# Second edge layer of a four-layer graph network: where the edge messages are turned

**Profiler page.** How to read it: one execution, slowest core, us unless ns; L and a number is a source line. 1 busy time by engine, 2 the same in 40 slices (tenths; PEclk the granted TensorE clock), 3 DMA queues, 4 the chain that set the end, 5 groups by cost and what they waited for, 6 DMA issues and landing times. The chain is left out here.

```text
span 6270.3 us, 115627 instructions
## 1 busy us (share of the span) xinstructions
PE 4618.0 (74%) x22351; PEld 2962.8 (47%) x22351; DVE 4234.9 (68%) x13899; ACT 3505.2 (56%) x8824; POOL 3406.1 (54%) x3543
## 2 busy tenths in 40 slices
PE   5777888888799997999997888788877774222222
PEld 2224555555444443666665666566655553222221
DVE  5667888888788887777776888788845553222222
ACT  6995666666699997565564555455544442111110
POOL 0004666666644443444443666566655555777777
PEclk9998999999999998999998888778878886555555
DMA  0002333333334343555554777566655553222222
GB/s 17 0 0 73 103 103 102 106 103 103 97 94 96 93 96 79 133 140 144 141 140 123 197 193 197 149 161 164 160 130 136 141 141 88 59 64 65 66 67 59
DMA packets 1144861, 677.32 MB, mean 108 GB/s; under 512 B 898421, under 2 KB 1096833, under 8 KB 1144744
## 3 DMA queue, kind: packets, MB, share of 16 engines
q1 hardware_dynamic: 1031784, 527.07, 31.0%
q0 software_dynamic: 112960, 148.99, 11.1%
HBM read 445.59 MB, written 232.61 MB: 108 GB/s over the span
## 5 line engine op out<-in xcount | busy, mean ns | idle before, releaser
L722 POOL DMA_INDIRECT xs<-t,idx x1176 | 1110.1, 944 | 942.9 <-DMA idx<-at 560.4
L722 POOL DMA_INDIRECT xs<-c,idx x784 | 762.8, 973 | 451.5 <-issue 227.3
L1195 PE MATMUL bank<-ident,msg 128*96 128x128 f32 (+1 forms) x1568 | 298.2, 323 | 825.7 <-ACT msg L990 736.7
L1493 DVE TENSOR_TENSOR_SCAN aggT<-goes,aggT,bank 96x512 f32<-96x512 f16 (+1 forms) x490 | 621.1, 1268 | 260.4 <-PE bank L1148 112.7
L1039 PE MATMUL bank<-cols,before 128*128 128x384 f32 x1756 | 746.6, 528 | 17.3 <-DVE wu_out L1332 14.1
L990 ACT ACTIVATE msg<-xs,now 128x96 f32<-128x96 f32 x784 | 225.6, 364 | 941.5 <-DMA xs<-c,idx 615.3
L1206 PE MATMUL bank<-w,aggT 96*128 96x96 f32 (+1 forms) x3136 | 565.4, 340 | 233.8 <-DVE aggT L1493 233.7
L1195 PEld LDWEIGHTS bank<-ident,msg 128*96 128x96 f32 (+1 forms) x1568 | 215.4, 159 | 980.1 <-ACT msg L990 613.6
L1206 PEld LDWEIGHTS bank<-w,aggT 96*128 96x128 f32 (+1 forms) x3136 | 521.7, 251 | 277.2 <-issue 194.4
L722 POOL DMA_INDIRECT xd<-in_x_dram,idx x392 | 373.3, 952 | 397.8 <-DVE xn L1563 230.2
L1668 DVE SCALAR_TENSOR_TENSOR y<-bank,now,rows 128x96 f32<-128x96 f32 x392 | 97.3, 311 | 717.7 <-PE bank L1206 717.7
(11 more groups left out here) (232 smaller groups left out, 11047.1 us busy)
## 6 DMA issues: line engine op xcount, KB each, us to landing
t<-xn SPq DMA_DIRECT2D x294, 192.0 KB, 2.2
xd<-t SPq DMA_DIRECT2D x294, 192.0 KB, 3.6
goes<-goes_d SPq DMA_DIRECT2D x392, 128.0 KB, 3.3
xd<-in_x_dram SPq DMA_DIRECT2D x196, 192.0 KB, 2.4
t<-xo SPq DMA_DIRECT2D x196, 192.0 KB
hd<-t SPq DMA_DIRECT2D x196, 192.0 KB
hs<-t SPq DMA_DIRECT2D x196, 192.0 KB
out_dram<-oo SPq DMA_DIRECT2D x196, 192.0 KB
```

The source lines that it names most:

```text
L722: nc.gpsimd.indirect_dma_start(out=into, out_offset=None, in_=table, in_offset=bass.IndirectOffsetOnAxis(ap=indices, axis=0)).then_inc(don ...
L1195: ins = nc.tensor.transpose(bank[g.at(2)][0:m, c * P:(c + 1) * P], msg[:, g.at(2), c, 0:m], ident[:])
L1493: nc.vector.tensor_tensor_scan(aggT[0:m, s, :], goes[0:m, s, 0:GE], source(g), aggT[0:m, before, GE - 1:GE], ALU.mult, ALU.add)\
```

**Starting point.**

| what | before |
|---|---|
| time, median of 3 runs (lowest to highest) | 6277.82 us (6273.39 to 6284.81) |
| profiled execution: its own time, its span | 6272.14 us, 6270.3 us |
| busy over the span: TensorE, its weight loads, VectorE, ScalarE, GpSimd | 74%, 47%, 68%, 56%, 54% |
| stretch 2800 to 3000 us, inside the second edge layer: TensorE, VectorE, ScalarE, GpSimd busy | 187.51, 156.68, 118.98, 82.31 of 200 us |
| granted TensorE clock in that stretch (1.00 is the 2.4 GHz level) | 1.00 |
| one round there, by two starts of ScalarE's first row norms (2999.85 and 3008.86 us) | 9.01 us |

**Computes.**

```python
def _L1_gnn_ref(h, Wm1, bm1, Wm2, bm2, Wu1, bu1, Wu2, bu2, drop_mask, src, dst):
    e = jnp.concatenate([h[src], h[dst]], axis=-1)
    e = jax.nn.relu(e @ Wm1 + bm1) @ Wm2 + bm2
    e = e * drop_mask
    m = jax.ops.segment_sum(e, dst, num_segments=n)
    z = jnp.concatenate([h, m], axis=-1)
    return jax.nn.relu(z @ Wu1 + bu1) @ Wu2 + bu2

h = jnp.maximum(_layernorm(x, axis=-1), 0.0)
x = x + _L1_gnn_ref(h, ..., edge_attr_96, src, dst)      # drop_mask = edge_attr_96, 50000 x 96
```

**Change tried.** TensorE no longer makes the messages tile by tile with the edges on the partitions; one product makes them with the features on the partitions, in bank 2. The drop rows are turned by TensorE in place of the masked messages, at lag 1 and at another place in its round, and ScalarE copies them from bank 5 to `tanh_g`. VectorE multiplies the messages by this copy, and its scan reads the result from `msgT` in place of bank 5. The stages' order and what they wait for change with it:

```diff
--- before.py
+++ after.py
@@ -365,7 +365,7 @@
         more("attr", (EG - 1) % 3, 16)
         e0["root"] = Count(sem("root_e0"))
         e1 = Phase(EG, dict(mx=1, norm_s=1, norm=1, tr_s=1, tr=1, evac_s=1, evac=1, hid=1, act=1, tok=1, msg=1, seg=1,
-                            agg=1, z=1, g=1, u=1, xr=1, zh=1, gh=1, uh=1, fin_h=1), dict(edge_slots, h_out=(3, 1, 1), x_in=(6, 1, 1), res=(6, 1, 1)))
+                            gate=1, agg=1, z=1, g=1, u=1, xr=1, zh=1, gh=1, uh=1, fin_h=1), dict(edge_slots, h_out=(3, 1, 1), x_in=(6, 1, 1), res=(6, 1, 1)))
         more("attr", (EG - 1) % 3, 16)
         e1["root"] = Count(sem("root_e1"))
         nd = Phase(NG, dict(my=1, norm=1, t1=1, r1=1, z1=1, g1=1, u1=1, x1=1),
@@ -563,7 +563,7 @@
                     if ph is e0:
                         need(sp, ph["tr_s"], g.j - 2)
                     else:
-                        need(sp, ph["msg"], g.j - 2)
+                        need(sp, ph["seg"], g.j - 2)
                     sp.sem_inc(sp_turn, 1)
                     first = g.j * GE
                     if is_last_group(g, EG):
@@ -940,6 +940,11 @@
                     nc.scalar.activation(m1[0:D, g.at(2), :], bank[2][0:D, :], ACT.Relu, bias=bias[:, 3:4])\
                         .then_inc(ph["act"].sem, 1)
 
+                def drop_copy(g):
+                    need(act, ph["seg"], g.j + 1)
+                    need(act, ph["msg"], g.j - 1)
+                    nc.scalar.activation(tanh_g[:, g.at(2), :], bank[5][0:D, :], ACT.Copy).then_inc(ph["gate"].sem, 1)
+
                 def home_act(g):
                     need(act, ph["zh"], g.j + 1)
                     need(act, ph["uh"], g.j - 1)
@@ -965,7 +970,7 @@
                     pipelined(act, EG, [(evac_d, 1), (update_act, 3), (hidden, 1), (edge_y, 4), (half_gate, 1),
                                         (norms, 0), (evac_s, 0)])
                 else:
-                    pipelined(act, EG, [(update_act, 4), (hidden, 2), (home_act, 1), (norms, 0), (evac_s, 0)])
+                    pipelined(act, EG, [(update_act, 4), (hidden, 2), (drop_copy, 2), (home_act, 1), (norms, 0), (evac_s, 0)])
 
             for k, ph in enumerate(conv):
                 def rows_in(g):
@@ -1136,16 +1141,13 @@
                         products(bank[4][0:D, :], mw2[:], m1[:, g.at(2), :], ph["tok"])
                         return
                     need(pe, ph["act"], g.j + 1)
+                    products(bank[2][0:D, :], wm2[:], m1[:, g.at(2), :], ph["tok"])
+
+                def turn_drop(g):
+                    need(pe, ph["attr"][g.at(3)], attr_landed(g))
+                    need(pe, ph["gate"], g.j)
                     for c in range(G):
-                        ins = nc.tensor.matmul(tok(bank[2])[:, c, :], m1[:, g.at(2), c * P:(c + 1) * P], wm2[:],
-                                               start=True, stop=True)
-                    ins.then_inc(ph["tok"].sem, 1)
-
-                def turn_messages(g):
-                    need(pe, ph["msg"], g.j + 1)
-                    need(pe, ph["agg"], g.j)
-                    for c in range(G):
-                        ins = nc.tensor.transpose(bank[5][0:D, c * P:(c + 1) * P], msg[:, g.at(2), c, 0:D], ident[:])
+                        ins = nc.tensor.transpose(bank[5][0:D, c * P:(c + 1) * P], drop[:, g.at(3), c, :], ident[:])
                     ins.then_inc(ph["seg"].sem, 1)
 
                 def upd_z(g):
@@ -1180,8 +1182,8 @@
                 if first:
                     pipelined(pe, EG, [(hid, 1), (upd_u, 3), (messages, 1), (upd_z, 2), (tr, 0)])
                 else:
-                    pipelined(pe, EG, [(upd_z, 4), (hid, 2), (turn_messages, 3), (home_z, 1), (upd_u, 4), (messages, 2),
-                                       (home_u, 1), (tr, 0)])
+                    pipelined(pe, EG, [(upd_z, 4), (hid, 2), (home_z, 1), (upd_u, 4), (messages, 2),
+                                       (home_u, 1), (turn_drop, 1), (tr, 0)])
                     need(pe, ph["fin_h"], EG)
                 need(pe, ph["xr"], EG)
 
@@ -1540,11 +1542,11 @@
 
                 def times_drop(g):
                     need(dve, ph["tok"], g.j + 1)
-                    need(dve, ph["attr"][g.at(3)], attr_landed(g))
+                    need(dve, ph["gate"], g.j + 1)
                     dve.sem_inc(dve_turn, 1)
-                    need(dve, ph["seg"], g.j - 1)
-                    nc.vector.tensor_tensor(msg[:, g.at(2), :, 0:D], tok(bank[2]),
-                                            drop[:, g.at(3), :, :], ALU.mult).then_inc(ph["msg"].sem, 1)
+                    need(dve, ph["agg"], g.j - 1)
+                    nc.vector.tensor_tensor(msgT[:, g.at(2), :], bank[2][0:D, :], tanh_g[:, g.at(2), :], ALU.mult)\
+                        .then_inc(ph["msg"].sem, 1)
 
                 def new_y(g):
                     need(dve, ph["u"], g.j + 1)
@@ -1604,7 +1606,7 @@
                     stages = [(new_y, 4), (edge_moments, 0), (moments_y, 4), (times_g(ph), 5), (times_gate, 2), (new_x, 5),
                               (sums, 2), (with_b, 0), (of_round, 0, EG + 4)]
                 else:
-                    sums = sums_of(ph, lambda g: bank[5][0:D, :], ph["seg"], D, ph["z"])
+                    sums = sums_of(ph, lambda g: msgT[:, g.at(2), :], ph["msg"], D, ph["z"])
                     stages = [(spread, 2), (times_drop, 3), (home_x, 2), (new_x, 5), (edge_moments, 0), (of_round, 0), (sums, 3)]
                 pipelined(dve, EG, stages)
                 need(dve, ph["z"], EG)
```

**Estimate beforehand.** A loop through TensorE and ScalarE was taken as the limit: the home activation starts at 1.06 + 0.58 + 0.48 = 2.12 us, not 2.36, saving 0.24 us in each of 98 rounds, 23 us, hence 6256 us, between 6240 and 6277.

**Outcome.** Run time stayed within half a per cent, down by 0.37%.

The changed kernel took 6254.38 us (median of six runs, 6237.44 to 6261.89) beside 6275.6 us for the kernel before on the same chip: a ratio of 0.9963, 95% interval 0.995 to 0.9976, or 21 us less. In a later set of five runs it took 6244.65 us beside 6274.98 us, ratio 0.9952 (0.9938 to 0.9965).

The account below looks back on a forecast made before the run.

Parts of the forecast that it names:

- a loop through two engines: TensorE and ScalarE: hidden layer, home product, home activation, eight norms, turn and next round's products set the round.
- The sum of the start: ScalarE's home activation: 1.06, 0.58 and 0.48 us make its start 2.12 us, a gain of 0.24 us a round.
- The strongest way to the other side: ScalarE's copy takes 0.8 us without overlap: start 2.54 us, about 6296 us; slower by over 0.2% had chance 0.07.
- TensorE's wait for the norms: At the turn of the second rows TensorE waits 0.56 us a round for ScalarE, 42.0 us in 75 rounds.
- Its wait for the turned messages: On VectorE: this wait is off the loop and goes away with the change; no size given.
- The wider multiply: On VectorE: the multiply of the messages fits in that engine's slack; no size given.
- The forecast of the layer: Second edge layer: a gain of 0.24 us a round over 98 rounds, 23 us.

Follow-up runs that it names:

- the fastest kernel: Changed kernel with ScalarE's copy in its idle gap and TensorE's turn of the second rows moved behind the next round's product of the summed rows: 6189.92 us, ratio 0.9871.

**Why the prediction was right.**

The prediction was 6256 us, in a range of 6240 to 6277 us; measured were 6254.38 us, beside 6275.6 us for the kernel before, and 6244.65 us in a second set. The main cause is the start of ScalarE's home activation in each round of the second edge layer. It fell from 2.36 to 2.12 us behind the second hidden product, because the transposes that stood ahead of the home product were moved elsewhere. Each of 98 rounds became 0.24 us shorter (9.01 to 8.77 us) and the layer ended 24.0 us sooner.

- **The limit is a loop through two engines.** The prediction read, from TensorE's one wait for ScalarE's norms, that the round is set by a chain that closes on itself (hidden product, home product, home activation, norms, turn of the second rows, next round's products), and not by TensorE's 94% of busy time. Shown: 0.22 us more work for TensorE in each round of the changed kernel cost nothing (6245.91 us beside 6244.65 us), while one copy more on ScalarE, ahead of the home activation, lengthened the round by 0.48 us and the time to 6296.85 us. The rival, that TensorE's work sets the pace, expected the reverse in both.
- **The gain is the place of the turn, not the new layout.** With the turn put back ahead of the home product, all else as changed, the kernel took 6280.15 us, no better than before (ratio 1.0002, 0.9993 to 1.001), and the home activation started at 2.36 us again. With the turn alone moved behind the home product in the old kernel, it took 6233.59 us, and the layer ended 17.8 us sooner than in the changed kernel.
- **The sum of the start.** The estimate was 1.06 us from the second hidden product to the hidden activation, 0.58 us for it and 0.48 us for the new copy; the trace has 1.06, 0.58 and 0.48. The copy was priced by its step to the next operation and not by its duration of 0.58 us, and that step decides between 0.24 and 0.14 us a round. The Trainium skill (ScalarE: Activation LUTs, section "What ACT_TABLE_LOAD costs") says that back-to-back activations overlap by about 93 ns; the trace agrees, with a copy of 0.58 us that pushes the next start by 0.48 us.
- **The copy is what the change paid.** The turn left its place ahead of the home product, worth 0.44 us a round (9.01 to 8.57 us with the turn alone moved), but the copy came into the loop, and 0.24 us remained. With the copy moved into ScalarE's idle time at the end of its round, the changed kernel took 6231.35 us and its round 8.57 us, as without a copy.
- **The strongest way to the other side did not come.** It had the copy at 0.8 us, a figure that no row gave, and without overlap, which made 6296 us. The copy took 581 ns in the mean where the like of it before took 578 ns.
- **One term was mis-sized, without effect.** The prediction took TensorE's wait for the norms as 0.56 us a round, as listed. From start to start it was 0.71 us, as two rows of the kernel before show:

```profile
3001.72 0.60 PE L1106 MATMUL bank<-ident,hs 128*96 128x128 f32 x4
...
3002.87 0.64 PE L1112 MATMUL bank<-ident,hd 128*96 128x128 f32 x4 [0.55 <-ACT hd L823]
```

  The second starts 1.15 us behind the first, and four transposes take 0.44 us (the step from the turned drop rows to the first rows in the changed kernel). With this turn moved behind the next round's product of the summed rows, the old kernel's round fell by 0.74 us to 8.27 us, and its time to 6201.01 us.
- **VectorE.** Its wait for the turned messages was off the loop, as predicted: it went, and with the turn put back (6280.15 us) it was gone as well and nothing was gained by that. A wait of 0.95 us a round for the message product came. The wider multiply takes 687 ns where it took 558 ns, which VectorE's waits took in: in the fastest kernel (6189.92 us) the same multiply stood in a round of 8.20 us.

The forecast of the layer (23 us) is better borne out than that of the total. The part behind the layer spread from 2870 to 2891 us over the profiles of this study, so differences of 10 us between single executions say nothing of the change, and that 6254.38 us came within 2 us of the forecast is in part luck: the second set lies 11 us off.

**What to carry to other kernels.**

Where a very busy engine has one regular wait, look for the loop through the other engine and ask what stands in program order between the product that releases it and the work that ends the wait. In this kernel a stage moved out of there was worth its full step (0.44 us a round for the turn), and work added elsewhere on the busy engine was free while there was wait to take it in (0.22 us a round). Here one line of stage order gave more than the rewrite: 6233.59 us for the old kernel with its turn moved by one stage, and 6201.01 us with the awaited turn itself moved later. Together with the new layout and the copy out of the way, that made 6189.92 us, where the engine's own work at last was the limit.

**What the runs showed that was not expected.**

The listed wait of TensorE was a lower bound here. In a kernel with the home product ahead of the hidden product and the copy in ScalarE's idle time, the list had no wait and 697.36 of 700 us busy, yet 0.22 us of added work a round was taken in without cost; the step between the starts of the two turns, 0.63 us against 0.44 us, had shown the room. Also, from one update product to the next, each sixth round of the changed kernel was longer: 8.96 us, then 8.84 us, where the others took 8.77 us. The kernel before has the same (9.20 and 9.16 us in most of them, where the others took 9.01 us), while in the fastest kernel, where TensorE's work is the limit, the rounds take 8.20 us throughout. The engines' loops hold six rounds; whether the jump back, on an engine in the loop, is the cause was not tested.
